# A transformer layer on one core: fewer plain float32 weight tiles, more split ones, and other buffer counts

## The diff under test

- Query and dense blocks have one plain unit and three split ones; key and value blocks keep two and two. So 16 of the 40 plain units become split.
- Plain turned units have 6 buffers instead of 8, split turned units 6 instead of 4.
- The masked scores are written to the tile of the probabilities, and the exponential works in place. VectorE's scores now wait until the probabilities of the head group before have been transposed; ScalarE's own wait for that is gone.
- Attention output has 4 slots instead of 5; each holds room for two plain and three split units.

```diff
-WHOLE_SLOTS, TURN_SLOTS = 8, 4
+WHOLE_SLOTS, TURN_SLOTS = 6, 6
-ATT_SLOTS = 5
-WHOLE_MOST, WHOLE_LEAST, FIRST_Q, LAST_DENSE = 2, 2, 4, 4
+ATT_SLOTS = 4
+WHOLE_MOST, WHOLE_LEAST = 2, 1
...
-        most = i < FIRST_Q if kind == "q" else i >= NQ - LAST_DENSE if kind == "dense" else True
-        return WHOLE_MOST if most else WHOLE_LEAST
+        return WHOLE_MOST if kind in "kv" else WHOLE_LEAST
...
-        sm_sb = sb("sm_sb", [P, G, P])
...
                 for kind, i in due(step, EXP):
-                    if i >= 1:
-                        act.wait_ge(p_transposed, i)
                     for h in range(G):
                         act.wait_ge(negmax_ready, G * i + h + 1)
-                        nc.scalar.activation(p_sb[:, h, :], sm_sb[:, h, :], ACT.Exp,
+                        nc.scalar.activation(p_sb[:, h, :], p_sb[:, h, :], ACT.Exp,
...
                 for kind, i in due(step, SCORE):
                     dve.wait_ge(scored, i + 1)
                     if i >= 1:
-                        dve.wait_ge(exp_ready, G * i)
+                        dve.wait_ge(p_transposed, i)
                     for h in range(G):
-                        nc.vector.tensor_tensor_reduce(out=sm_sb[:, h, :], in0=scores[:, h * P:(h + 1) * P], in1=mask[:],
+                        nc.vector.tensor_tensor_reduce(out=p_sb[:, h, :], in0=scores[:, h * P:(h + 1) * P], in1=mask[:],
```

## The computation

```
x = x + xattn(layernorm(x), ctx)                 # softmax(x ctx^T) ctx
qkv = layernorm(x) @ w_qkv.T                     # w_qkv: 6144 x 512, float32
scores = einsum(q, k) / sqrt(128), causal; probs = softmax(scores)
x = x + (probs @ v) @ w_dense.T                  # w_dense: 512 x 4096, float32
x = x + (silu(h @ W_gate.T) * (h @ W_up.T)) @ W_down.T,  h = layernorm(x)
```

## Where the time went without the edit

| | |
|---|---|
| time, median of 3 (lowest, highest) | 162.26 us (162.11, 163.27) |
| profiled execution: own time / span | 162.58 us / 160.6 us |
| TensorE busy, 46 to 60, 60 to 80, 80 to 100, 100 to 120 us | 14.00, 20.00, 20.00, 20.00 us |
| VectorE in the same stretches | 11.00, 14.64, 15.93, 13.55 us |
| ScalarE in the same stretches | 8.00, 13.98, 12.96, 11.85 us |
| GpSimd in the same stretches | 6.23, 9.28, 11.50, 10.96 us |
| transfers in the same stretches | 220, 220, 222, 224 GB/s |
| TensorE's granted clock over the span | 0.998 |

### One profiled run, no edit

The page is one execution under the profiler, slowest core; times in us unless marked ns, Lnnn a source line. Parts: engine busy times, 40 slices in busy tenths (PEclk is TensorE's granted clock), DMA queues, the critical chain, the costliest instruction groups (busy, mean ns, idle before and its releaser), DMA issues.

```text
span 160.6 us, 2385 instructions
## 1 busy us (share of the span) xinstructions
PE 154.1 (96%) x784; PEld 107.1 (67%) x786; DVE 100.5 (63%) x244; ACT 85.9 (53%) x202; POOL 53.3 (33%) x52
## 2 busy tenths in 40 slices
PE   7799999999899999999999999999999988999993
PEld 2568887455556758767686876768586765445992
DVE  0476869987667595796868779777833226213332
ACT  3164558915026673975847767383857100997320
POOL 2100000478314463464573817457364101000000
PEclk9999999999999999999999999999999999999999
DMA  4999999999999999999999999999999794000001
GB/s 138 327 390 323 212 222 221 224 221 222 222 221 221 221 218 219 218 219 222 220 224 222 223 223 220 217 224 161 290 236 246 157 290 103 0 0 4 0 0 65
DMA packets 66443, 31.34 MB, mean 195 GB/s; under 512 B 23040, under 2 KB 64256, under 8 KB 66432
## 3 DMA queue, kind: packets, MB, share of 16 engines
q1 hardware_dynamic: 66288, 30.94, 97.9%
q10 hardware_dynamic: 144, 0.26, 0.6%
HBM read 25.43 MB, written 0.26 MB: 160 GB/s over the span
## 4 chain that ended last, share of the span: by engine, by line
PE 82%; issue 7%; DMA 4%; POOL 2%; DVE 1%; ACT 1%; SPq 1%; POOLq 0%; ACTq 0%
PE bank L447 18%; PE bank L601 8%; PE bank L399 7%; PE bank L494 6%; PE bank L463 6%; PE bank L465 6%; PE bank L464 6%; PE bank L543 4%; DMA raw<-in_ctx 4%; PE bank L560 4%; PE bank L379 3%; PE bank L503 2%; PE bank L622 2%; PE bank L624 2%; POOL wt_lo L354 2%
## 5 line engine op out<-in xcount | busy, mean ns | idle before, releaser
L354 POOL TENSOR_TENSOR wt_lo<-turned_split,wt_hi 128x512 fp32r<-128x512 f32 x40 | 50.5, 1282 | 64.9 <-ACT wt_hi L655 64.9
L655 ACT ACTIVATE wt_hi<-turned_split 128x512 fp32r<-128x512 f32 x40 | 24.4, 622 | 1.2 <-DVE turned_split L785 1.2
L785 DVE STREAM_TRANSPOSE turned_whole<-raw 128x512 f32<-128x512 f32 x34 | 22.7, 686 | 2.5 <-PE bank L447 1.8
L447 PE MATMUL bank<-turned_whole,xT_full 128*128 128x512 f32 x48 | 23.0, 594 | 0.1
L785 DVE STREAM_TRANSPOSE turned_split<-raw 128x512 f32<-128x512 f32 x34 | 22.6, 684 | 0.0
L726 ACT ACTIVATE p_sb<-sm_sb,s_negmax 128x128 f32<-128x128 f32 x32 | 12.5, 390 | 11.9 <-DVE s_negmax L883 11.9
L463 PE MATMUL bank<-wt_hi,xT_hi 128*128 128x512 f32 x34 | 15.7, 462 | 0.0
L447 PE MATMUL bank<-turned_whole,aT_full 128*128 128x512 f32 x28 | 14.1, 592 | 0.0
L792 DVE TENSOR_TENSOR wt_lo<-bank,wt_hi 128x512 fp32r<-128x512 f32 x16 | 10.6, 686 | 4.7 <-ACT wt_hi L647 4.6
L465 PE MATMUL bank<-wt_hi,xT_lo 128*128 128x512 f32 x34 | 13.4, 395 | 0.0
L464 PE MATMUL bank<-wt_lo,xT_hi 128*128 128x512 f32 x34 | 13.3, 391 | 0.0
(11 more groups left out here) (122 smaller groups left out, 277.8 us busy)
## 6 DMA issues: line engine op xcount, KB each, us to landing
raw<-in_L_attn_w_qkv SPq DMA_DIRECT2D x36, 256.0 KB, 6.8
raw<-in_L_attn_w_dense SPq DMA_DIRECT2D x32, 256.0 KB, 6.9
raw<-in_ctx SPq DMA_DIRECT2D x3, 1024.0 KB, 10.3
ffn_wt<-in_L_attn_w_qkv SPq DMA_DIRECT2D x12, 256.0 KB, 6.9
raw<-in_ctx SPq DMA_DIRECT2D x4, 256.0 KB, 4.2
x_sb<-in_x ACTq DMA_DIRECT2D x1, 256.0 KB, 3.9
out<-raw SPq DMA_DIRECT2D x2, 128.0 KB, 1.8
ffn_wt<-in_L_ffn_W_gate SPq DMA_TRANSPOSE x1, 12.1
```

The source lines that it names most:

```text
L354: nc.gpsimd.tensor_tensor(wt_lo[:, n_split[u] % WT_SLOTS, :], turned(u), wt_hi[:, n_split[u] % WT_SLOTS, :].bitcast(F32), ALU.subtract).th ...
L447: nc.tensor.matmul(dst[:], full, turned(u), start=first, stop=False).then_inc(unit_used, 1)
L655: nc.scalar.activation(wt_hi[:, n_split[u] % WT_SLOTS, :], turned(u), ACT.Copy).then_inc(turned_hi_ready, 1)
L785: nc.vector.transpose(turned(u).rearrange("p (j b) -> p j b", b=32), part).then_inc(unit_turned, 1)
```

## On the chip

Faster: a run takes 1.6% less time than it did.

The changed kernel takes 159.77 us (median of 4, 159.62 to 159.86) against 162.32 us (median of 4, 162.11 to 163.27): ratio 0.9837, 95% interval 0.9814 to 0.9861, so 1.4 to 1.9% faster. The forecast was 160.9 us: the direction was right, the gain (1.4 us) about half of the measured one (2.55 us). The time lies at the lower edge of the forecast range, 159.7 to 162.6 us, and the outcome called likeliest, a change within 1%, did not come.

The account below looks back on a forecast made before the run. TensorE, without idle time from 46 to 120 us, sets the pace by number and length of its products. From 162.32 us, 1.6 us saved by 16 units, less 0.3 us lost to VectorE's wait, gave 160.9 us, range 159.7 to 162.6.

Parts of the forecast that it names:

- the outcome called likeliest: Whole kernel: a time within 1% of the kernel before, chance 0.46, against 0.41 for faster by over 1%.
- it saves 0.08 us; in the last dense blocks 0.15: TensorE, query and dense blocks: saving for each of 16 converted units, 1.3 to 2.4 us in all, taken as 1.6.
- I take off 0.3 us: VectorE, near 108.2 us: a TensorE further ahead finds VectorE late on transfers, so 0.3 us of the gain is lost.
- GpSimd still keeps up, with less room: GpSimd, a query and a dense block together: six subtractions, 7.7 us, fit in a period of some 9.2 us.
- The slower outcome that the prediction named: Last blocks: GpSimd falls behind, TensorE waits for low parts, 0.3 us in 8 pairs; 163.4 us; slower by over 1%: 0.13.
- The exponential in place and four slots do not wait: Attention: next scores wait only on transposes three units earlier, and four attention output slots cause no wait; no cost.

## Looking back

### Why the prediction was right in direction and too small

**Main cause.** From 46 to 120 us TensorE is never idle, and a split unit (three fp32r products of 0.23 us, 0.70 us) holds it 0.16 us shorter than a plain float32 unit (0.86 us). Sixteen units were converted: 2.50 us by the length of TensorE's loop (88.76 to 86.26 us), and 162.32 to 159.77 us in time. With the 16 units converted in the kernel before (with the buffers they need and four slots of attention output, the exponential left as it was) the kernel took 159.67 us; with the in-place exponential and the four slots but no unit converted it took 162.35 us. The loop got shorter by 0.02 us with no unit converted, 1.32 us with 8 and 2.50 us with 16.

**The step that failed: "it saves 0.08 us; in the last dense blocks 0.15".** The mechanism was right, the size of this term was not. The prediction held that a split unit costs 0.77 us behind transposes or other plain products, and so took 1.6 us for 16 units. That 0.77 was the distance between the starts of two matmul records (86.05 to 86.82 us in the trace before). The record of an fp32r product behind float32 transposes starts 0.08 us early, and the transposes look as much too short: 0.36 us by starts, where the same four take 0.44 us ahead of a plain unit. By ends, as the chain of waits lists them, a split unit takes 0.70 us within 0.02 everywhere, and one whole query block, from the start of its first plain unit to that of the next block, fell from 3.55 to 3.39 us. With only the 8 query blocks converted, where every converted unit stands between a plain product and transposes, the period between two groups' scores fell from 9.30 to 9.13 or 9.16 us: about 0.16 us for one unit, not 0.08. The term was 2.5 us, not 1.6.

**"I take off 0.3 us" for VectorE waiting on transfers: did not come.** The prediction held that a faster TensorE would find VectorE late, since it had waited 0.42 us for a transfer already. VectorE shows no wait for a transfer in the loop after the change. The transfers of that trace were faster (258 against 224 GB/s from 100 to 120 us), but with the units alone converted they ran at 225 GB/s, VectorE did not wait for them there either, and the time was 159.67 us. The single wait of 0.42 us in the trace before was no sign of a limit. These 0.3 us and the 0.9 us above make the miss: 1.3 us forecast, 2.5 measured.

**"GpSimd still keeps up, with less room": right.** Six subtractions take 7.5 us back to back (7.7 us by the mean of their records) in a period of 8.99 us; GpSimd was busy 16 to 17 us of 20 from 80 to 120 us, and TensorE did not wait for a low part. With a seventh (dense blocks without a plain unit) they take 8.74 us against the 8.83 us that TensorE would need; a wait of 0.9 us for ScalarE in each period came on top, the period rose to 9.65 us and the time to 165.76 us. The slower outcome that the prediction named lies one unit in every dense block beyond this change.

**"The exponential in place and four slots do not wait": right.** They neither cost nor bring time by themselves: without a converted unit the kernel took 162.35 us, the kernel before, timed beside it, 162.38 us. What the exponential in place gives is memory, the 2 KB a partition of the tile of masked scores; it was not needed here, since the units ran with that tile kept. Four slots of the larger attention output take 16 KB where five of the smaller took 15.

### What to carry to other kernels

Where TensorE has no idle time, convert work by its price there, and price it over one whole block of the loop, between two records of the same type, or from one end to the next in the chain of waits; starts of records can shift time between neighbours where the type of the product changes (here 0.08 us behind transposes). Then add up the new work of each helping engine for one period: with 7.5 of 8.99 us GpSimd's work was free, with 8.74 of 8.83 us it was not, because the engine also had to wait for its neighbours, and a gain of 2.5 us turned into a loss of 3.4 us.

### What the hardware showed that was not expected

A plain float32 product of 128 x 512 costs TensorE 0.86 us and an fp32r product of the same size 0.23 us, so three of the fast type are cheaper than one plain one; both at a granted clock of 1.00 of the 2.4 GHz level. The ratio is 3.7. The Trainium skill, page "FP8 and Floating Point Precision", section "TensorE Precision Notes", says that true FP32 takes four passes through the array. The trace comes near that, with 3.7 times the length of an fp32r product; that an fp32r product is a single pass is shown by no run here.

From 100 to 120 us six kernels that ask for the same bytes, one profiled execution each, show 224 to 258 GB/s, with no relation to the time (241 GB/s in 162.35 us, 225 GB/s in 159.67 us). Part of this is where the stretch cuts the stream: in the kernel before, the reads of the weight blocks ran at 215 and 224 GB/s (100 to 104 and 104 to 108 us), the feed-forward weights behind them at 278 (112 to 116 us), and they begin earlier or later in each kernel. In the changed kernel the block reads were faster too, 254 GB/s from 100 to 104 us; what sets their rate was not tested.
